# Two-layer graph attention on one core: the weight stage's engine programs written out step by step, x held whole, and the presence flags of tiles 1 to 3 converted by GpSimd's DMA queue

**Profile.** How to read it: one execution, slowest core, us unless ns; L and a number is a source line. 1 busy time by engine, 2 the same in 40 slices (tenths; PEclk the granted TensorE clock), 3 DMA queues, 4 the chain that set the end, 5 groups by cost and what they waited for, 6 DMA issues and landing times.

```text
span 1488.1 us, 36363 instructions
## 1 busy us (share of the span) xinstructions
PE 1442.9 (97%) x12874; PEld 1269.7 (85%) x12874; DVE 1222.7 (82%) x2796; ACT 923.5 (62%) x853; POOL 257.3 (17%) x327
## 2 busy tenths in 40 slices
PE   8669999999999999999999999999999999999998
PEld 7557888888888888888888888888788888888886
DVE  5989898888888889888888888877777777777775
ACT  6999888888888888888888888863001000010000
POOL 0002121212212122121222212121110001000010
PEclk9889999999999999999999999999999999999999
DMA  8579999999999999999999999951211111111110
GB/s 274 176 244 351 338 353 345 330 353 339 337 346 314 360 329 362 340 324 357 339 345 327 352 332 350 318 152 51 64 55 56 59 53 55 55 54 58 53 55 23
DMA packets 173626, 348.85 MB, mean 234 GB/s; under 512 B 78752, under 2 KB 124448, under 8 KB 140832
## 3 DMA queue, kind: packets, MB, share of 16 engines
q1 hardware_dynamic: 172592, 348.24, 71.8%
q10 hardware_dynamic: 1008, 0.26, 0.1%
HBM read 302.32 MB, written 29.36 MB: 223 GB/s over the span
## 4 chain that ended last, share of the span: by engine, by line
PE 90%; DVE 5%; ACT 2%; DMA 1%; issue 1%; POOL 1%; ACTq 0%; DVEq 0%; POOLq 0%
PE psum L1156 57%; PE psum L1246 30%; PE psum L1171 1%; ACT present L475 1%; PE psum L1124 1%; PE psum L1209 1%; DMA adj_in<-in_adj 1%; DVE masks L789 0%; PE psum L1165 0%; DMA b_sb<-in_b_col 0%; ACT edges L483 0%; PE psum L1112 0%; DVE edges L699 0%; DVE scratch L264 0%; DVE edges L690 0%
## 5 line engine op out<-in xcount | busy, mean ns | idle before, releaser
L1156 PE MATMUL psum<-wts_neg,masks 128*128 128x258 f16 x3968 | 883.3, 274 | 0.0
L1156 PE MATMUL psum<-wts_pos,masks 128*128 128x258 f16 x3968 | 883.2, 273 | 0.0
L475 ACT ACTIVATE present<-adj_in,sig_bias 128x2048 fp8e3<-128x2048 int32 x256 | 503.9, 1991 | 3.2 <-issue 1.9
L1156 PEld LDWEIGHTS psum<-wts_pos,masks 128*128 128x128 fp8e4 x3968 | 387.4, 98 | 50.2
L1156 PEld LDWEIGHTS psum<-wts_neg,masks 128*128 128x128 fp8e4 x3968 | 386.2, 97 | 51.2
L1246 PE MATMUL psum<-s_row,masks 128*128 128x258 f16 x3584 | 412.5, 273 | 2.9 <-DVE masks L789 2.9
L1246 PEld LDWEIGHTS psum<-s_row,masks 128*128 128x128 fp8e4 x3584 | 349.7, 98 | 55.5 <-issue 3.4
L1072 POOL TENSOR_TENSOR veps<-mv,eps 128x1 f32<-128x1 f32 x128 | 152.1, 1189 | 1145.9 <-DVE mv L845 1145.9
L789 DVE TENSOR_SCALAR masks<-words 128x1024 uint16<-128x1024 uint16 x768 | 269.1, 419 | 76.0 <-DMA words<-codes 37.7
L483 ACT ACTIVATE edges<-s_row,neg_thr 128x2048 int8<-128x2048 f32 x128 | 255.1, 1994 | 54.7 <-DVE codes L704 54.7
L632 ACT ACTIVATE acc<-psum,scale_first 128x258 f32<-128x258 f32 x64 | 30.5, 477 | 402.9 <-PE psum L1246 396.4
(11 more groups left out here) (146 smaller groups left out, 884.9 us busy)
## 6 DMA issues: line engine op xcount, KB each, us to landing
adj_in<-in_adj SPq DMA_DIRECT2D x256, 1024.0 KB, 6.8
words_dram<-words SPq DMA_DIRECT2D x64, 256.0 KB, 6.2
present<-words_dram SPq DMA_DIRECT2D x64, 256.0 KB, 2.6
xh_dram<-scratch SPq DMA_DIRECT2D x64, 128.0 KB, 6.3
masks<-in_x SPq DMA_DIRECT2D x16, 256.0 KB, 4.4
x_res<-in_x SPq DMA_DIRECT2D x64, 64.0 KB, 5.8
x_res<-xh_dram SPq DMA_DIRECT2D x64, 64.0 KB, 1.8
out<-scratch SPq DMA_DIRECT2D x64, 64.0 KB, 1.6
```

The lines of the kernel that those rows point to most:

```text
L475: nc.scalar.activation(present[:, q, :].bitcast(FLAG), adj_in[:, q, :], ACT.Sigmoid, bias=sig_bias[:, 0:1], scale=64.0, saturate=False).th ...
L1156: last = nc.tensor.matmul(acc_ps[b][kind][:, 0:COLS], stationary(masks[:, b, kind], j), wts[:, j, :], start=(n == 0), stop=(n == TILES - 1))
```

**Old kernel.**

| what | value |
|---|---|
| time, median of 3 runs | 1488.78 us (1487.54 to 1490.03) |
| the profiled execution, own time and span | 1489.88 us, span 1488.1 us |
| PE (TensorE) busy | 1442.9 us, 97% of the span |
| DVE (VectorE) busy | 1222.7 us, 82% |
| ACT (ScalarE) busy | 923.5 us, 62% |
| POOL (GpSimd) busy | 257.3 us, 17% |
| chain that ended last | PE 90%, DVE 5%, ACT 2%, DMA 1% |

**Task.**

```python
h = x @ W.T + b_W
a1, a2 = a_vec[:128], a_vec[128:]
e = (h @ a1)[:, None] + (h @ a2)[None, :] + b_a[0]
e = jnp.where(e > 0, e, 0.2 * e)
attention = softmax(where(adj > 0, e, -9e15), axis=1)
x = layernorm(x + attention @ h)

H = x @ W_fc + b_fc
scores = (H @ w_att[:128])[:, None] + (H @ w_att[128:])[None, :] + b_att
alpha = softmax(where(adj > 0, scores, -1e9), axis=1)
x = layernorm(x + alpha @ H)
```

**Modification.**

- In the projection stage x is put into its own 16 places (over wts_pos), so its loads wait for nothing. The spreading of s2 comes after the chunk loop. The bias is no longer added to h: it is added by GpSimd to the residual rows (`add_bias`) instead. ScalarE copies seven chunks of h and VectorE nine. The columns for the scores are two sums on VectorE in place of two small matmuls, and TensorE starts with nine matmuls on ones.
- The branch and the low edges of tile 0 move from the projection stage into the weight stage, which is written out call by call on VectorE and ScalarE. Two groups of wts_neg, not three, get their product from VectorE. Shares of tile 1 are put beside groups 4, 5 and 7, not 5, 6 and 7.
- The flags of tiles 1 to 3 are made by DMA: GpSimd's queue transfers the int32 quarter straight into `present` with conversion to FLAG. ScalarE's twelve activations for them go, and the ordinary loads into adj_in go from tile 0 on to tile 4.

```diff
-        neg_on_dve = (0, 3, 6)
+        neg_on_dve = (0, 1)
+        h_on_dve = (1, 3, 4, 5, 8, 9, 12, 13, 14)
...
+        BY_DMA = (1, 2, 3)
...
+            load_x(0, 6)
+            for q in range(QUARTERS):
+                sp.dma_start(adj_in[:, q, :], adj_v[0, 0, :, q, :]).then_inc(adj_landed[q], 16)
+                load_x(6 + 4 * q, min(10 + 4 * q, CHUNKS))
...
-            for q in range(QUARTERS):
-                feed(q, 1)
             turn_words(0)
             for q in range(QUARTERS):
-                feed(q, 2)
+                feed(q, 4)
...
+            def copy_h(c):
+                act.wait_ge(s12_made, c + 1)
+                nc.scalar.copy(h_all[:, c * XT:(c + 1) * XT, :].rearrange("p (n k) d -> p n k d", n=2),
+                               h_ps(c % 2)[:, :, :, 0:D]).then_inc(h_out_act, 1)
...
-            P_, S_ = make_present, make_signs
-            flags_beside = (
-                ((P_, 0, 1), (P_, 1, 1)), ((S_, 2, 1), (P_, 2, 1)), ((S_, 3, 1), (P_, 3, 1)),
-                ((P_, 0, 2), (P_, 1, 2)), ((S_, 2, 2), (P_, 2, 2)), ((S_, 3, 2), (P_, 3, 2)),
-                ((P_, 0, 3), (P_, 1, 3)), ((S_, 2, 3), (P_, 2, 3)))
...
+            scaled_denominators((0, 1))
+            denominators((0, 1))
+            dve.wait_ge(scaled, 1)
+            product_pos(0)
+            product_pos(1)
+            product_neg(0)
+            low_pos(0)
+            dve.wait_ge(h_added, 1)
+            dve.wait_ge(s2_copied, CHUNKS // 2)
+            make_branch(0)
+            product_neg(1)
+            product_pos(2)
+            make_edges_low(0)
+            low_pos(1)
+            low_neg(0)
+            product_pos(3)
+            low_pos(2)
+            low_neg(1)
+            make_edges_high(0)
+            make_codes(0)
+            product_pos(4)
+            make_branch(1)
+            low_pos(3)
+            make_edges_low(1)
+            make_masks(0)
+            product_pos(5)
+            low_neg(2)
+            make_edges_high(1)
+            low_pos(4)
+            make_codes(1)
+            low_neg(3)
+            low_neg(4)
+            make_branch(2)
+            dve.wait_ge(lo_neg, early)
+            make_masks(1)
+            product_pos(6)
+            low_pos(5)
+            low_neg(5)
+            make_edges_low(2)
+            product_pos(7)
+            low_neg(6)
+            make_edges_high(2)
+            low_pos(6)
+            make_codes(2)
+            low_neg(7)
+            low_pos(7)
+            make_branch(3)
+            make_edges_low(3)
...
+            def convert(q, n):
+                pool.wait_ge(edges_low if q < 2 else edges_high, n)
+                pool.dma_start(present[:, q, :].bitcast(FLAG), adj_v[n % 2, n // 2, :, q, :]).then_inc(
+                    flags_landed[q], 16)
+
+            for n in BY_DMA:
+                for q in range(QUARTERS):
+                    convert(q, n)
...
-            for c in range(CHUNKS + 3):
+            for c in range(CHUNKS + 2):
                 if c < CHUNKS:
                     transpose_x(c)
-                if c == 1:
-                    small_products()
-                if 2 <= c < CHUNKS + 2:
+                if c >= 2:
                     make_h(c - 2)
-                if c >= 3:
-                    spread_s2(c - 3)
+            for c in range(CHUNKS):
+                spread_s2(c)
...
-            beside = {5: (0, 1, 2), 6: (3, 4, 5), 7: (6, 7)}
+            beside = {4: (0, 1, 2), 5: (3, 4, 5), 7: (6, 7)}
```

More of the change, by code:

```diff
@@ L123, in build_two_layer_gat @@
             "p (t d) -> p t d", d=D)
-        x_in = masks[:, 1].rearrange("p a k i -> p (a k i)").bitcast(F32)[:, 0:XSLOTS * XT * D].rearrange(
-            "p (b k d) -> p b k d", b=XSLOTS, k=XT)
+        x_in = wts_pos[:, :, :].rearrange("p t c -> p (t c)").bitcast(F32)[:, 0:TILES * D].rearrange(
+            "p (b k d) -> p b k d", b=CHUNKS, k=XT)
         scratch = sb("scratch", [P, 2, GJ * D], F32)
@@ L163, in build_two_layer_gat @@
         x1T_sb = rep
-        ones = w0_sb
+        ones = sb("ones", [P, D], F32)
         b1_row = sb("b1_row", [P, D], F32)
@@ L214, in build_two_layer_gat @@
         const_in, eye_in, later_in = sem("const_in"), sem("eye_in"), sem("later_in")
-        w0t_in, bias_in, dve_const, branch_half = sem("w0t_in"), sem("bias_in"), sem("dve_const"), sem("branch_half")
-        x_in_landed = [sem(f"x_in_landed{k}") for k in range(XSLOTS)]
-        small_done, h_rhs_ready = sem("small_done"), sem("h_rhs_ready")
+        w0t_in, bias_in, dve_const = sem("w0t_in"), sem("bias_in"), sem("dve_const")
+        score_consts = sem("score_consts")
+        x_in_landed = [sem(f"x_in_landed{k}") for k in range(CHUNKS)]
+        h_rhs_ready = sem("h_rhs_ready")
         xT_done, xT_copied = sem("xT_done"), sem("xT_copied")
-        h_done, h_added, h_out = sem("h_done"), sem("h_added"), sem("h_out")
+        h_done, h_added, h_out_act, h_out_dve = sem("h_done"), sem("h_added"), sem("h_out_act"), sem("h_out_dve")
+        x_biased = sem("x_biased")
+        flags_landed = [sem(f"flags_landed{q}") for q in range(QUARTERS)]
         s2_done, s2_copied = sem("s2_done"), sem("s2_copied")
@@ L258, in build_two_layer_gat @@
         block = ctx.enter_context(nc.Block())
-        CONSTS = 3
+        BIASES = 2
+        WARM = 9
         LATER = 3
@@ L282, in low_half, with wait_h @@
                 slot.rearrange("p (j d) -> p j d", d=D), ALU.mult, ALU.add)
+        BY_DMA = (1, 2, 3)
+        def wait_h(engine, c):
+            if c in h_on_dve:
+                engine.wait_ge(h_out_dve, h_on_dve.index(c) + 1)
+            else:
+                engine.wait_ge(h_out_act, c + 1 - sum(d < c for d in h_on_dve))
         def stationary(mask, j):
@@ L293, in _, with load_x @@
         def _(sp):
[L294 to L306, removed]
+            def load_x(first, last):
+                for c in range(first, last):
+                    sp.dma_start(x_in[:, c].rearrange("p (k e) d -> p k (e d)", e=2), x_chunks[c]).then_inc(
+                        x_in_landed[c], 16)
+            load_x(0, 6)
+            for q in range(QUARTERS):
+                sp.dma_start(adj_in[:, q, :], adj_v[0, 0, :, q, :]).then_inc(adj_landed[q], 16)
+                load_x(6 + 4 * q, min(10 + 4 * q, CHUNKS))
+            sp.dma_start(ba_sb[:, :], ba.to_broadcast([P, 1])).then_inc(bias_in, 16)
             for dst, src in ((w1_sb[:, :], w1), (b1_row[:, :], b1.to_broadcast([P, D])),
@@ L484, in make_signs @@
                                      bias=neg_thr[:, ds(t, 1)]).then_inc(signs_made, 1)
[L486 to L491, removed]
-            nc.scalar.activation(veps[:, :], sig_bias[:, 0:1], ACT.Exp)
[L493 to L501, removed]
+            for c in range(CHUNKS + 3):
+                if c < CHUNKS:
+                    copy_xT(c)
+                if c >= 3 and c - 3 not in h_on_dve:
+                    copy_h(c - 3)
+                if c in (6, 10, 14):
+                    make_present(c // 4 - 1, 0)
+            nc.scalar.activation(veps[:, :], sig_bias[:, 0:1], ACT.Exp)
             def copy_acc(n, u=0):
@@ L541, in _ @@
-            P_, S_ = make_present, make_signs
-            flags_beside = (
-                ((P_, 0, 1), (P_, 1, 1)), ((S_, 2, 1), (P_, 2, 1)), ((S_, 3, 1), (P_, 3, 1)),
-                ((P_, 0, 2), (P_, 1, 2)), ((S_, 2, 2), (P_, 2, 2)), ((S_, 3, 2), (P_, 3, 2)),
-                ((P_, 0, 3), (P_, 1, 3)), ((S_, 2, 3), (P_, 2, 3)))
[L546 to L555, removed]
+                high_half(wts_neg, slots_neg[n], NG - 1 - n, 1.0 / LO).then_inc(hi_neg, 1)
@@ new lines, in exponentials, with row_factors @@
+            def exponentials():
+                act.wait_ge(bias_ready, 1)
+                nc.scalar.activation(v[:, 0, :], s12[:, :, 1], ACT.Exp, bias=cst[:, 3:4])
+                nc.scalar.activation(v[:, 1, :], s12[:, :, 1], ACT.Exp, bias=cst[:, 4:5], scale=SLOPE).then_inc(
+                    exp_out, 1)
+            def row_factors():
+                act.wait_ge(rows_in, 1)
+                nc.scalar.activation(alpha[:, :], zM[:, :], ACT.Exp)
+                nc.scalar.activation(beta[:, :], zlow[:, :], ACT.Exp).then_inc(rows_out, 1)
@@ new lines, in _ @@
+            copy_s2(0)
+            copy_s2(1)
+            exponentials()
+            copy_s2(2)
+            copy_s2(3)
+            copy_s2(4)
+            copy_s2(5)
+            copy_s2(6)
+            copy_s2(7)
+            copy_s2(8)
+            copy_s2(9)
+            copy_s2(10)
+            copy_s2(11)
+            hi_pos_half(0)
+            row_factors()
+            act.wait_ge(h_added, 1)
+            act.wait_ge(s2_copied, 12)
+            make_signs(2, 0)
+            copy_s2(12)
@@ new lines, in _ @@
+            copy_s2(13)
+            copy_s2(14)
+            hi_neg_half(0)
+            hi_pos_half(1)
+            hi_pos_half(2)
+            make_present(3, 0)
+            copy_s2(15)
+            hi_neg_half(1)
+            act.wait_ge(s2_copied, CHUNKS)
```

(157 more changed lines are left out.)

66 lines of the change are left out of this document (29 added, 37 removed).

**Forecast.** TensorE was taken as all but full from about 115 us, so only earlier projection and weight stages or a lesser stall behind them would help: 1488.8 - 9 - 3 = 1477 us, range 1469 to 1489 us.

**Effect.** The kernel now needs 0.57% more time.

The changed kernel takes 1497.26 us, median of four runs (1495.95 to 1498.51), against 1488.37 us for the kernel before; the ratio is 1.0057, with a 95% interval of 1.0044 to 1.0069. It is 0.6% slower, where 0.8% faster was forecast.

What follows compares the result with a forecast made beforehand.

Steps and rivals of the forecast that it cites:

- the stall near 140 us: Around 137 us ScalarE waited 8.64 us for adj_in and TensorE stood; tile 4 loaded early should mostly remove it, some 3 us.
- The first product 7 us earlier: Projection stage: s2 spreading, 9.9 us of TensorE, leaves the chunk loop; first product starts 7 us before its 45.28 us.
- VectorE's own list hardly changes: Weight stage: one 1.2 us product goes, tile 0's branch and low edges come in; last low half at about 99 us.
- Three groups of matmuls behind it: Weight stage on TensorE: only three groups, about 5 us, follow the last low half; tile 1's shares end at 104 to 107 us.
- The relief of ScalarE brings nothing by itself: Weight stage: ScalarE loses twelve flag activations, 24 us in all, but that is not the sum's gain.
- An earlier end of tile 1's shares moves the end by as much: TensorE all but full from about 115 us, so tile 1's shares ending earlier gives a gain of about 9 us.
- The way to the slower side: Weight stage: converted quarters taking 10 us or more, not 6.8, stall VectorE and delay masks; about 1500 us; slower given 0.13.

**Why the prediction was wrong.**

The main cause of the slower time, shown by a run: the change put 4 MB of plain loads for tile 4 on SyncE's queue right ahead of the transposition of tile 1's codes, while the converting transfers filled the same DMA engines. The transposition took 13.6 us from issue to landing (3.8 us before), and VectorE, whose next written step was the masks made from it, stood for 9.10 us. With those loads issued behind the transposition and nothing else changed, the wait was 1.69 us and the kernel took 1490.36 us, ratio 1.0011, against 1.0057 for the changed kernel. A second part was shown too: with the half-kilobyte attention bias loaded early in place of behind all of x, the kernel took 1492.73 us, ratio 1.0021. With both, it took 1487.71 us, ratio 0.9985.

These two waits explain why the kernel became slower, not the whole miss. The forecast stood 20 us below the measured time. The two repairs together give back about 11 us; the kernel with both is 0.15% faster than the kernel before, where 0.8% was forecast. The other half of the miss lies in later steps of the sum, told below: how long tile 1's matmuls go on behind the last low half, how much of an earlier end of them reaches the end of the kernel, and the stall near 140 us, which was to go.

Point by point:

- **The first product 7 us earlier.** It came at 42.65 us in place of 45.28, so 2.6 us. The mechanism held (TensorE's chunk loop lost its spreading of s2), but the term was too large, because VectorE stood 4.55 us for the attention bias, whose load the diff had moved from ScalarE's queue to SyncE's, behind all of x. With that load early the chunk loop's last step on VectorE ended 7.5 us sooner than in the kernel before, and the first product came at 39.10 us, 6.2 us sooner: some small steps on the scores now stand ahead of it.
- **"VectorE's own list hardly changes", so the last low half at about 99 us.** This is the step that failed. VectorE's work from the first product to the last low half was even less than before (55.8 us, 59.4 in the kernel before), but the sum took a list of steps as if it had no waits. It finished at 110.5 us, where the kernel before had finished at 106.2, with 10.75 us of idle for two transpositions in it. In the old order VectorE had 11.7 us of other work between tile 1's codes and its masks, in the new one 4.7 us. The kernel before shows transpositions landing 3.2 to 8.1 us after their issue, so the slack that the new order leaves was to be set against those. With tile 4's loads moved the last low half ended at 102.5 us.
- **Three groups of matmuls behind it, about 5 us.** They took 7.5 us, and 8.5 us with tile 4's loads moved, where the kernel before took 8.9. So the shares of tile 1 ended at 118.0 us, not at 104 to 107, and even with both repairs at 109.7.
- **The relief of ScalarE brings nothing by itself.** That was right: with the converting transfers alone put into the kernel before, ScalarE had 22 us less to do between 60 and 120 us and the time was the same, 1488.60 us, ratio 0.9999.
- **An earlier end of tile 1's shares moves the end by as much.** This failed as well, and it hid behind the first error. With tile 4's loads moved, the shares ended at 111.0 us, 4 us sooner than the 115.1 us of the kernel before, and the time was no shorter (ratio 1.0011). With both repairs they ended 5.4 us sooner and the time fell by 2.2 us. TensorE then stood 6.0 us for ScalarE's copy of tile 1's x1. With that copy moved ahead too, it stood 5.2 us for VectorE's rows in its place and the time stayed (1488.36 us). In the eight traces taken the end follows the start of tile 5's codes on VectorE within 3 us, which points to VectorE's chain of tiles; no run isolates it.
- **The stall near 140 us goes, since tile 4 is loaded early.** TensorE's stall there grew from 3.4 to 6.0 us. I had read its cause from the chain that ended last, which puts 8.64 us to a load of adj_in. ScalarE's timeline of the kernel before tells it otherwise:

```profile
140.83 2.00 ACT L475 ACTIVATE present<-adj_in,sig_bias 128x2048 fp8e3<-128x2048 int32 x1 [1.20 <-DMA adj_in<-in_adj]
143.88 2.00 ACT L483 ACTIVATE edges<-s_row,neg_thr 128x2048 int8<-128x2048 f32 x1 [1.05 <-DVE codes L704]
145.79 0.24 ACT L514 COPY rep<-psum 128x128 f32<-128x128 f32 x1
```

  The load cost 1.20 us, and behind it ScalarE still had to wait for VectorE's codes ahead of the signs and the copy. A faster load could not have helped.
- **The way to the slower side: converting transfers too slow, so that VectorE waits for flags.** The side came true, at 1497.26 us where I said about 1500, but not by this mechanism: no wait for flags of tiles 1 to 3 stands in VectorE's list. A converted quarter landed 4.7 us after its issue at best, 7.3 us in the median and 14.5 us at worst; an ordinary load of 1 MB in the kernel before took 6.8 us in the median, and 5.3 us from 50 to 110 us. In the run with the converting transfers alone VectorE had no wait for flags either. The Trainium skill, page "DMA: Bandwidth & Descriptors", section "Anatomy of one DMA — SWDGE (gpsimd) path", gives a fit of 2.0 us and the bytes at 436 GB/s for a transfer issued from GpSimd; for 1 MB read that makes an estimate of 4.4 us. The best case here, 4.7 us, agrees, and the median lies above it. The cost was what these transfers, and the burst beside them, did to a third one.

Whether the long issue of the transposition (9.40 us) comes from SyncE's queue itself, which still held work of the burst, or from the DMA engines being full, the runs don't separate: moving the loads took away both. The traces narrow it. In the changed kernel the burst's last load landed at about 89 us, and the transposition's issue ended at 89.73 us; with the bias loaded early the two came at about 85.7 and 86.36 us. With the converting transfers alone put into the kernel before, the burst's last load had landed nearly 4 us ahead of the transposition, whose issue then took 1.23 us and which landed in 7.9 us. So converting transfers without plain loads under way go with some 4 us more than the 3.8 us of the kernel before, and the long issue was seen only with plain loads still under way. The burst without converting transfers was not run. The Trainium skill, page "DMA: Bandwidth & Descriptors", section "SWDGE vs HWDGE vs iDMA", says that GpSimd's and SyncE's transfers lie in different queues of each DMA engine, which takes turns between them. The trace agrees: from 80 to 94 us SyncE's queue had 53.0% and GpSimd's 48.5% of the engines' time. By that rule converting transfers can slow a transposition down but not lock it out.

**What to carry to other kernels.**

In a list of steps written out by hand, compare the work that stands between a transfer's start and its use with the transfer's time when the DMA engines are full, not with its time alone. When a change takes a pacing wait away from loads (here each load had waited for an engine to free its buffer), see what is issued behind the burst on the same queue, and put the small and urgent transfers ahead. Before summing a gain on the engine that is busy to the end, find the wait at which it next meets another engine's chain: here 5.4 us gained ahead of that wait were worth 2.2 us at the end.

**What the hardware showed beyond that.**

- A transposition can hold its queue for 9.40 us at issue, where 1.24 us is the median in the kernel before; its issue fell to 1.33 us as soon as the loads stood behind it. The issue took nearly the same time (9.39 us) when the whole stage ran 3.4 us earlier.
- A half-kilobyte load took 12.5 us to land behind x and tile 0's quarters on SyncE's queue, and VectorE stood 4.55 us of the projection stage for it. Issued third on that queue it landed in 4.1 us.
- Converting int32 to one-byte flags in a transfer kept the reading rate: with only two converting quarters running the DMA engines moved some 100 GB/s as counted by bytes written, which is 400 GB/s read. So the GB/s of the profile undercount such transfers by the ratio of the types, here four. The bytes of all queues fell from 348.85 to 339.50 MB with the change, while the bytes read from HBM stayed at 302.3 and 302.4 MB.
